# Attention with the gated outputs kept feature by token, and each slot's work in another order

## The diff under test

The output matmul now takes the values as weights, written twice side by side, and streams the turned weights, so the output stands with the 64 features (twice) on the partitions and the 128 queries along them. The gates for this layout are turned on TensorE, stored to DRAM and loaded back, each gate's row repeated over 64 partitions, per head. VectorE multiplies output and gates; the four transposes are gone. The softmax weights are divided by their sum on ScalarE before they are turned. The low part of the gated output and the doubled values are made on GpSimd. The output weights come in three slots instead of one load. In each slot the scores come first on TensorE, the maximum first on VectorE, and on ScalarE the exponential ahead of the copy of the weights, the normalisation, and the high parts of queries and keys.

```diff
-WEIGHTS_AFTER, INVERTED_AFTER, OUTPUT_AFTER, TURNED_AFTER, PROJECTED_AFTER = 1, 2, 3, 4, 5
+WEIGHTS_AFTER, OUTPUT_AFTER, SPLIT_AFTER, PROJECTED_AFTER = 1, 3, 4, 5
+GATE_SLOTS, WO_SLOTS, VALUE_SLOTS = 2, 3, 4
...
+            def load_gates(h, columns, sem_):
+                rows_ = gates_dram[h * E:(h + 1) * E, columns].rearrange("(c e) q -> e c q", e=2)
+                for e in range(2):
+                    sp.dma_start(gT[e * PD:(e + 1) * PD, h % GATE_SLOTS, :, columns],
+                                 rows_[e].partition_broadcast(PD)).then_inc(sem_, 16)
...
+            def gated_low(unit):          # GpSimd
+                pool.wait_ge(s["uT_sb"], unit + 1)
+                pair, side = unit // 2 % 2, unit % 2
+                nc.gpsimd.tensor_tensor(uT_lo[:, pair, :, side, :], uT_f[:, unit % 2, :, :],
+                                        uT_hi[:, pair, :, side, :].bitcast(F32), ALU.subtract).then_inc(s["uT_low"], 1)
...
@@ ScalarE, slot t
-                    i = t - TURNED_AFTER
+                    i = t - SPLIT_AFTER
...
-                        nc.scalar.copy(uT_hi[:, i // 2 % 2, :, i % 2, :], bank[3 + i % 2][:].rearrange("p (c t) -> p c t", c=CH))
-                    if t == T_HEAD1 and not first:
-                        high_parts(b * PAIRS + hp, 1)
-                    if t == T_HEAD0 and not ending:
-                        high_parts(b * PAIRS + hp + 1, 0)
+                        nc.scalar.copy(uT_hi[:, i // 2 % 2, :, i % 2, :], uT_f[:, i % 2, :, :]).then_inc(s["uT_sb"], 1)
+                    if t < UNITS:
+                        act.wait_ge(s["s_max"], base + t + 1)
+                        ...
+                        nc.scalar.activation(probs[:, t % 2, :], bank[t % 2][:], ACT.Exp, bias=smax[:, t:t + 1],
+                                             accum_out=ssum[:, t:t + 1]).then_inc(s["s_exp"], 1)
                     i = t - WEIGHTS_AFTER
...
                         nc.scalar.copy(pT[:, i % 2, :], bank[2][:]).then_inc(s["pT_ready"], 1)
                     if t < UNITS:
-                        (the exponential stood here)
+                        act.wait_ge(s["sum_inverted"], base + t + 1)
+                        nc.scalar.mul(probs[:, t % 2, :], probs[:, t % 2, :], srec[:, t:t + 1]).then_inc(s["s_normal"], 1)
                     if t == T_HEAD1 and not first:
+                        high_parts(b * PAIRS + hp, 1)
                         keys_again(b * PAIRS + hp, 1)
                     if t == T_HEAD0 and not ending:
+                        high_parts(b * PAIRS + hp + 1, 0)
                         keys_again(b * PAIRS + hp + 1, 0)
@@ VectorE, slot t
+                    if t < UNITS:
+                        dve.wait_ge(s["s_mm"], base + t + 1)
+                        nc.vector.tensor_reduce(smax[:, t:t + 1], bank[t % 2][:], AX, ALU.max, negate=True)\
+                          .then_inc(s["s_max"], 1)
                     i = t - OUTPUT_AFTER
...
-                        nc.vector.scalar_tensor_tensor(u_sb[:, i % 2, :, :], o, srec[:, i % UNITS:i % UNITS + 1], g,
-                                                       ALU.mult, ALU.mult).then_inc(s["u_ready"], 1)
-                    i = t - TURNED_AFTER
...
-                        nc.vector.tensor_tensor(uT_lo[...], bank[3 + i % 2][...], uT_hi[...], ALU.subtract)
+                        nc.vector.tensor_tensor(uT_f[:, i % 2, :, :], o, gT[:, h % GATE_SLOTS, :, st * P:(st + 1) * P], ALU.mult)\
+                            .then_inc(s["u_ready"], 1)
                     if t < UNITS:
-                        (the maximum stood here)
+                        dve.wait_ge(s["s_exp"], base + t + 1)
+                        nc.vector.reciprocal(srec[:, t:t + 1], ssum[:, t:t + 1]).then_inc(s["sum_inverted"], 1)
                     if t == T_HEAD1 and not first:
                         low_parts(b * PAIRS + hp, 1)
@@ TensorE, slot t
+                    (the two matmuls of the scores, first in the slot)
                     i = t - OUTPUT_AFTER
...
                         for j in range(ST):
-                            last = nc.tensor.matmul(bank[5][:, 0:PD], pT[:, i % 2, j * P:(j + 1) * P],
-                                v_all[:, 2 * hpi + head, j, :], start=j == 0, stop=j == ST - 1)
-                    i = t - TURNED_AFTER
-                        transpose4(bank[3 + i % 2], [u[:, c * P:(c + 1) * P] for c in range(CH)])
+                            v = v_twice[:, (2 * hpi + head) % VALUE_SLOTS, j, :, :].rearrange("p a r -> p (a r)")
+                            last = nc.tensor.matmul(output_bank(i)[:, 0:P], v, pT[:, i % 2, j * P:(j + 1) * P],
+                                                    start=j == 0, stop=j == ST - 1)
+                    i = t - WEIGHTS_AFTER
+                        pe.wait_ge(s["s_normal"], base + i + 1)
+                        transpose4(bank[2], [probs[:, i % 2, j * P:(j + 1) * P] for j in range(ST)])
                     i = t - PROJECTED_AFTER
                     (the projection, then the next pair's matmuls)
-                    (the scores and the transposes of the weights stood here)
```

More of the change, by code:

```diff
@@ L127, in build @@
         wlo = sb("wlo", [P, NW * 512], F32R)
-        wo = sb("wo", [P, H, CH * D])
+        wo = sb("wo", [P, WO_SLOTS, CH * D])
         wsel = sb("wsel", [P, 2 * H * E])
@@ L235, in build @@
         pT = sb("pT", [P, 2, S])
-        u_sb = sb("u_sb", [P, 2, E, PD])
+        uT_f = sb("uT_f", [P, 2, CH, P])
         uT_hi = sb("uT_hi", [P, 2, CH, 2, P], F32R)
         uT_lo = sb("uT_lo", [P, 2, CH, 2, P], F32R)
+        goT = sb("goT", [P, S])
+        gT = sb("gT", [P, GATE_SLOTS, CH, S])
+        v_twice = sb("v_twice", [P, VALUE_SLOTS, ST, 2, PD])
+        gates_dram = nc.dram_tensor("gates_dram", (P, S), F32).ap()
         step_banks = [bank[i][0:KEYS, :] for i in range(2)]
@@ L272, in w_loaded, with wo_loaded, gT_loaded, output_bank @@
             return s["w_loaded_odd" if c % 2 else "w_loaded_even"]
+        def wo_loaded(h):
+            return s[("wo_loaded_0", "wo_loaded_1", "wo_loaded_2")[h % WO_SLOTS]]
+        def gT_loaded(h):
+            return s["gT_odd" if h % GATE_SLOTS else "gT_even"]
+        def output_bank(i):
+            return bank[3 if i % 2 else 5]
         def known(m):
@@ L326, in _, with load_wo, store_gates @@
                 load_chunk(c)
-            sp.dma_start(wo[:].rearrange("p a d -> p (a d)"), ins["wo"]).then_inc(s["loaded_last"], 16)
+            def load_wo(h):
+                sp.dma_start(wo[:, h % WO_SLOTS, :], ins["wo"][:, h * CH * D:(h + 1) * CH * D]).then_inc(wo_loaded(h), 16)
+            def store_gates(i, columns):
+                sp.wait_ge(s["goT_ready"], i + 1)
+                sp.dma_start(gates_dram[:, columns], goT[:, columns]).then_inc(s["go_stored"], 16)
+            def load_gates(h, columns, sem_):
[3 more added lines that the diff above has]
+                                 rows_[e].partition_broadcast(PD)).then_inc(sem_, 16)
+            for h in range(WO_SLOTS):
+                load_wo(h)
+            known_tokens = slice(0, KNOWN * P)
+            for i, columns in enumerate((known_tokens, LAST_TOKENS)):
+                store_gates(i, columns)
+                sp.wait_ge(s["go_stored"], 16 * (i + 1))
+                for h in range(GATE_SLOTS):
+                    load_gates(h, columns, gT_loaded(h) if i else s["gT_known"])
+            for h in range(H):
+                if h + WO_SLOTS < H:
+                    sp.wait_ge(s["wo_split"], h + 1)
+                    load_wo(h + WO_SLOTS)
+                if h + GATE_SLOTS < H:
+                    sp.wait_ge(s["u_ready"], ST * (h + 1))
+                    load_gates(h + GATE_SLOTS, slice(0, S), gT_loaded(h))
             for i, part in enumerate(TILE_HALVES):
@@ L605, in _, with output_high, output_low, value_sum @@
             rstd(LN_X1, LAST)
-            def split_output(h):
+            def output_high(h):
+                pool.wait_ge(wo_loaded(h), 16 * (h // WO_SLOTS + 1))
+                copy(whi[:, h * CH * D:(h + 1) * CH * D], wo[:, h % WO_SLOTS, :]).then_inc(s["wo_high"], 1)
+            def output_low(h):
                 part = slice(h * CH * D, (h + 1) * CH * D)
-                own.done(copy(whi[:, part], wo[:, h, :]))
-                nc.gpsimd.tensor_tensor(wlo[:, part], wo[:, h, :], whi[:, part].bitcast(F32), ALU.subtract)\
+                pool.wait_ge(s["wo_high"], h + 1)
+                nc.gpsimd.tensor_tensor(wlo[:, part], wo[:, h % WO_SLOTS, :], whi[:, part].bitcast(F32), ALU.subtract)\
                     .then_inc(s["wo_split"], 1)
-            for h in range(H):
+            def value_sum(h):
+                twice = v_twice[:, h % VALUE_SLOTS, :, :, :]
+                if h >= VALUE_SLOTS:
+                    pool.wait_ge(s["o_mm"], ST * (h - VALUE_SLOTS + 1))
+                own.count(copy(twice[:, 0:KNOWN, :, :], v_all[:, h, :, :].unsqueeze(2).to_broadcast([P, KNOWN, 2, PD])))
                 pool.wait_ge(s["vm_ready"], h + 1)
```

(99 more changed lines are left out.)

30 lines of the change are left out of this document (11 added, 19 removed).

## The computation

```python
def _gate(x, Wsel):                      # 16 heads, 8 experts a head, 2 chosen
    s = sigmoid(einsum('bsd,hed->bhse', x, Wsel))
    ...
    return s * mask

def _moe_attn(x, Wq, Wk, Wv, Wo, Wsel_v, Wsel_o):
    q = _rope(einsum('bsd,hdp->bhsp', x, Wq))          # p = 64
    k = _rope(einsum('bsd,hdp->bhsp', x, Wk))
    gv = _gate(x, Wsel_v)
    v = einsum('bsd,bhse,hedp->bhsp', x, gv, Wv)
    att = softmax(einsum('bhsp,bhtp->bhst', q, k) / sqrt(64), axis=-1)
    o = einsum('bhst,bhtp->bhsp', att, v)
    go = _gate(x, Wsel_o)
    return einsum('bhsp,bhse,hepd->bsd', o, go, Wo)
```

## The kernel as it stood

| what | value |
|---|---|
| time, median of 3 runs | 714.42 us (714.32 to 714.58) |
| profiled execution, its own time | 714.72 us |
| its span (core 7, the slowest) | 712.9 us (all cores 710.6 to 712.9) |
| TensorE, VectorE busy | 596.5 us (84%), 645.4 us (91%) |
| ScalarE, GpSimd busy | 516.2 us (72%), 311.5 us (44%) |
| first and last maximum of a unit (64 units) | 473.4 and 683.9 us, so 3.34 us a slot |
| exponential of a unit and the read of its sum (ScalarE) | 0.69 us, 0.20 us; the next operation starts 0.80 us after the exponential |
| copy of the turned weights (ScalarE) | 0.59 us; the exponential behind it starts 0.48 us after its start |
| scaling by gates, low part of the output, maximum (VectorE) | 0.75, 0.69 and 0.68 us |
| exponential to exponential, slots 6 to 7 and 0 to 1 | 3.33 us, 3.45 us |
| mean granted TensorE clock | 0.990 to 0.995 of full speed |

### One profiled run, no edit

The page is one execution under the profiler, slowest core; times in us unless marked ns, Lnnn a source line. Parts: engine busy times, 40 slices in busy tenths (PEclk is TensorE's granted clock), DMA queues, the critical chain, the costliest instruction groups (busy, mean ns, idle before and its releaser), DMA issues.

```text
span 712.8 us, 18188 instructions; the slowest of 8 cores (710.6 to 712.9 us)
## 1 busy us (share of the span) xinstructions
PE 596.5 (84%) x3997; PEld 477.9 (67%) x3997; DVE 645.4 (91%) x5456; ACT 516.2 (72%) x2194; POOL 311.5 (44%) x590
## 2 busy tenths in 40 slices
PE   4466657899986789997679999779999999999996
PEld 2344445666654566665456666658999999999986
DVE  2799999999999999999999999789888888888866
ACT  2788888788887888888778888446576676675742
POOL 1454453667664266666426666425304214215001
PEclk9999999999999999999999999979999999999998
DMA  4122217000000000000000000000000000000000
GB/s 108 32 75 75 61 30 252 1 3 2 1 2 1 3 1 2 2 2 2 2 0 2 2 2 2 1 1 1 2 1 1 2 1 1 1 2 2 1 2 16
DMA packets 5819, 12.53 MB, mean 18 GB/s; under 512 B 976, under 2 KB 2640, under 8 KB 5584
## 3 DMA queue, kind: packets, MB, share of 16 engines
q1 hardware_dynamic: 5712, 11.37, 5.8%
HBM read 11.10 MB, written 0.26 MB: 16 GB/s over the span
## 4 chain that ended last, share of the span: by engine, by line
DVE 55%; PE 37%; POOL 3%; issue 2%; ACT 2%; DMA 1%; POOLq 0%; DVEq 0%; ACTq 0%
DVE terms L1009 10%; PE bank L1279 9%; DVE terms L976 9%; DVE bank L986 8%; PE bank L1585 8%; DVE k_scores L1001 7%; PE bank L1612 6%; DVE terms L989 6%; DVE terms L996 5%; DVE coeffs L1014 4%; PE bank L1625 2%; PE bank L1626 2%; PE bank L1392 2%; PE bank L1539 2%; PE bank L1443 2%
## 5 line engine op out<-in xcount | busy, mean ns | idle before, releaser
L1372 PE MATMUL bank<-base_scores,raw 32*32 32x31 f32 (+15 forms) x896 | 131.2, 230 | 85.0 <-DVE raw L996 69.4
L1372 PEld LDWEIGHTS bank<-base_scores,raw 32*32 32x32 f32 x896 | 79.2, 135 | 157.8 <-DVE raw L996 141.3
L714 ACT ACTIVATE bank<-k_scores,shift 32x32 f32<-32x32 f32 x448 | 140.0, 313 | 53.2 <-DVE k_scores L1001 38.9
L723 ACT ACTIVATE k_scores<-bank,coeffs 32x31 f32<-32x31 f32 (+1 forms) x448 | 121.4, 271 | 16.2 <-PE bank L1372 5.9
L1009 DVE CUSTOM_DVE_ANT_0 terms<-k_scores,bank 32x32 f32<-32x32 f32 x446 | 113.5, 254 | 1.6 <-ACT k_scores L723 0.4
L1001 DVE SCALAR_TENSOR_TENSOR k_scores<-bank,score,shift 32x1 f32<-32x1 f32 x447 | 91.0, 204 | 0.0
L976 DVE CUSTOM_DVE_ANT_0 terms<-k_scores,bank 32x32 f32<-32x32 f32 x447 | 88.7, 198 | 0.0
L989 DVE CUSTOM_DVE_ANT_0 terms<-k_scores,bank 32x32 f32<-32x32 f32 x447 | 80.2, 179 | 0.0
L450 POOL TENSOR_TENSOR vm<-vm 128x256 f32<-128x256 f32 (+1 forms) x32 | 19.1, 597 | 132.3 <-DVE vm L1112 131.0
L996 DVE CUSTOM_DVE_ANT_0 terms<-coeffs,bank 32x32 f32<-32x32 f32 x448 | 76.3, 170 | 0.0
L865 ACT COPY pT<-bank 128x512 f32<-128x512 f32 x64 | 37.4, 585 | 53.6 <-PE bank L1279 53.3
(11 more groups left out here) (254 smaller groups left out, 1729.1 us busy)
## 6 DMA issues: line engine op xcount, KB each, us to landing
wraw<-in_wsplit SPq DMA_DIRECT2D x21, 256.0 KB, 2.8
wo<-in_wo SPq DMA_DIRECT2D x1, 4096.0 KB, 17.3
rows<-in_rows SPq DMA_DIRECT2D x1, 320.0 KB, 4.9
xs<-in_x SPq DMA_DIRECT2D x1, 256.0 KB, 3.6
w<-in_w SPq DMA_DIRECT2D x1, 256.0 KB, 5.8
out<-probs SPq DMA_DIRECT2D x2, 128.0 KB, 1.8
attn_rows<-in_attn_rows SPq DMA_DIRECT2D x1, 128.0 KB, 4.6
wsel<-in_wsel SPq DMA_DIRECT2D x1, 128.0 KB, 4.7
```

The lines of the kernel that those rows point to most:

```text
L714: nc.scalar.activation(by_slot(e_row[n % 2]), row(m, u), ACT.Exp, bias=shift[:, n % 2:n % 2 + 1], scale=-1.0, accum_out=z_row[n % 2]).then ...
L723: nc.scalar.activation(key_block(m)[:, u, after(u):], column_bank[:, 0:ROWS - after(u)], ACT.Identity, scale=coeffs[:, m % 2, 1, c:c + 1]) ...
L1372: nc.tensor.matmul(column_bank[:, 0:ROWS - after(u)], raw[:, n % 4, 0:1].to_broadcast([KEYS, KEYS]), base_scores[:, m % 2, after(u):ROWS], ...
```

## On the chip

The edit cost 2.2% of the run time.

| | before | after |
|---|---|---|
| time, median | 714.5 us | 730.7 us (729.4 to 731.1) |
| ratio, 95% interval | | 1.0224 (1.0206 to 1.0242) |
| span of the core shown | 712.9 us | 728.5 us |
| first to last maximum of a unit | 210.5 us | 225.9 us |
| what follows the last maximum | 29.0 us | 29.6 us |

A forecast was written before the change was run, and what follows sets the result against it. The prediction took the longer ScalarE and VectorE chain between exponentials, no longer TensorE alone, to bound the attention. Transitions +12 us, last pair -3, start and drain +1, stated as about +9: 723 us, range 703 to 735.

The forecast's parts named there:

- Taking four transposes out of each slot relieves TensorE, and it stops setting the pace: Attention, TensorE: dropping the gated output's transposes saves about 0.38 us a slot, 3.0 us a pair.
- The output matmul over 128 columns costs nothing more: Attention, TensorE: streaming 128 columns for 64 adds nothing, as eight passes of about 0.12 us look paced by weight loads.
- Exponential to exponential 5.1 us in slots 6 and 0: ScalarE then VectorE, through high parts, low parts and next maximum: 5.1 us, where before it took 3.3 to 3.5.
- The rotation delays the next maximum: Slots 3 and 5: projections come after the scores on TensorE, so the 1.6 us rotation delays the next maximum.
- 28.5 us a pair, 1.8 us more than before: Attention, one pair of heads: 10.1 us, two slots of 2.3 and about 13.8 make 28.5, up from 26.7.
- the two long slots: Slots 0 and 6 of a pair, with high and low parts in the chain: 10.1 us together.
- the two behind them: The slots following slots 0 and 6 in a pair: 2.3 us each.
- slots 1 to 5: Rest of a pair, near TensorE's pace of 3.2 us with the last rotation behind: about 13.8 us.
- Seven transitions cost 12 us: Attention, from pair to pair: the 1.8 us more a pair, over seven transitions, costs 12 us.
- the last pair wins back 3: Last pair of heads: being without the transitions' longer chains, it gains 3 us.
- start and drain cost 1: The start, and GpSimd's subtraction (1.28 us) in the drain: together 1 us added.
- the slack of two buffers absorbs the chains: 691 us: Attention rival: buffer slack hides the longer chains, TensorE holds 23.7 us a pair, kernel 691 us; faster given 0.25.

## Afterwards

### Why the prediction was right, and where its sum was short

The main cause of the outcome (730.7 us for 714.5) is one chain in two of the eight slots of every pair of heads. ScalarE makes the high parts of the next queries and keys at the end of its slot; VectorE makes the low parts from them, ahead of its next maximum; the next exponential waits for that maximum. With only the low parts moved behind the next maximum (and in those slots the inversion of the sums ahead of the gated output) the kernel took 711.5 us, 19.2 us less, and with the high parts moved forward on ScalarE alone 716.6 us. Part of those 19.2 us is TensorE's clock, which fell behind the waits: matmuls whose result nobody reads, put into the waits of the changed kernel, took it from 730.7 to 724.0 us, and added to the kernel with the low parts moved they gained nothing that stands clear of the noise (710.7 for 711.5 us, both at 0.9944 of the kernel before). On the slowest core the chain is worth 8.2 us of the loss and the clock 7.9.

Point by point:

- *Slower, 723 us, range 703 to 735.* Right in direction, and 7.7 us short of the measured 730.7; the forecast loss was 9 us, the measured one 16.2. The range held because it was wide enough for the missing clock term, which was not foreseen.
- *Taking four transposes out of each slot relieves TensorE, and it stops setting the pace.* Right: TensorE's busy time fell by 13.8 us in all, and in the attention it is busy 22.95 of 27 us where it was busy for all of it. Between the transposes of slot 2 and slot 6 it still runs without a pause.
- *The output matmul over 128 columns costs nothing more.* Nearly: its eight passes take 1.05 us for 1.00, about 0.05 us a slot or 3 us over 64 units, on an engine that no longer set the pace.
- *Exponential to exponential 5.1 us in slots 6 and 0.* Right: 5.13 and 5.27 us. Two small misses cancel: the next operation starts 0.68 us behind the exponential and not 0.80, and the normalisation takes 0.63 us and not 0.55.
- *The rotation delays the next maximum.* Right in kind: the exponential behind it waits 1.75 to 1.96 us for the maximum. Its own price was not tried apart. In slots 2 to 5 TensorE runs without a pause, so only the last rotation, ahead of slot 6, is sure to count; at full clock these four slots took 13.63 us, less than the 14.55 of before.
- *28.5 us a pair, 1.8 us more than before.* This is the step that failed, in its size. The pair beginning at 566.01 us took 30.19 us. The one pair of six whose clock stayed at 1.00 took 28.59 us, as forecast; the other five took 30.14 to 30.19. At full clock its parts hold as well: the two long slots took 10.40 us (10.1 forecast), the two behind them 4.56 (4.6), slots 2 to 5 13.63. For these the forecast had 13.8 under the name of "slots 1 to 5", though slot 1 was already among the two behind; and they took 3.08, 4.14, 2.28 and 4.13 us, so that only their sum is near four slots of TensorE's pace, which is partly luck. The missing term is the clock: the sum took slots 1 to 5 at TensorE's full pace, and in those five pairs it fell to the lower level behind the waits (0.53 over 3.6 us where it was read), 1.58 us a pair and 7.9 in all. Before the change TensorE did not pause there. Throwaway matmuls in the waits brought the clock to 1.00 and 6.7 us back; the forecast was short by 7.7. A second, smaller error is the pair before: 210.5 us over 63 slots gave 26.7 us, an average with the cheaper last pair in it, where the pairs in question took 27.22. The chain cost 1.37 us a pair and not 1.8, 8.2 us in all.
- *Seven transitions cost 12 us, the last pair wins back 3, start and drain cost 1, together +9.* These terms add up to 10, or 10.6 with 7 x 1.8 = 12.6, and not to 9. Measured from the exponential of slot 1 to that of the next pair, the seven transitions cost 8.6 us at full clock; from slot 1 on the last pair took 2.3 us less (14.55 us for 16.83); the first slot took 1.2 us more (3.64 for 2.47), and what follows the last maximum 0.6 us more. That is 8.1 us without the clock, where the forecast said 9, and 16.0 with it; the first maximum came 0.4 us earlier, which leaves the 15.6 us between the two spans. So the transitions were overpriced by 3.4 us and the other terms underpriced by 1.5; that 8.1 is near the 9 forecast is in part luck of these errors and of the addition.
- *On the other side, the slack of two buffers absorbs the chains: 691 us.* It did not. Even with the low parts moved a pair takes 26.80 us, not 23.7; ScalarE is then busy 22.65 of 27 us, and the exponential still waits for maxima behind a rotation. What would free it was not tried.

The added passes were a rival explanation: normalisation on ScalarE, low parts on GpSimd, gates by DMA. All of them are in the kernel that took 711.5 us, so none makes the loss. No instruction is shown waiting for the gates' transfers, though DMA is busy 47% in the window. They can bind when the order is put back: with TensorE's old order and the high parts ahead of the exponential the new layout took 745.5 us. The scores then stood behind a projection that waits for GpSimd's low parts (19.4 us of waiting between 480 and 690 us) and behind the next pair's matmuls, which wait for VectorE; which of the two costs how much is open. The new order on the old layout took 763.0 us, with one more pass between exponential and maximum than the change has, and a clock below 1.00 in most windows. Layout and order depend on each other; neither alone is the improvement, and both together, with one pair of operations moved, are 0.56% faster than before (interval 0.41 to 0.70).

### What to carry to other kernels

When an engine's work is moved out of the way, write down the loop that is left from one instance of the central operation to the next, across all in-order queues, and include the side jobs of the slots that have them. A job that needs another engine's fresh result belongs behind the operation whose input is already there: here two operations of 0.69 us placed ahead of a ready maximum cost 19 us in all, the clock's part among them. Once TensorE no longer sets the pace, count what its clock does behind the new pauses, and price the stretch behind them at the lower level.

### What the runs showed of the hardware

The clock did not answer to the same pauses in the same way. In the changed kernel TensorE paused 1.17, 0.99 and 1.89 us between 556 and 568 us and then ran at 0.53 for 3.6 us. One pair later it paused 1.18, 0.99 and 1.89 us, and the matmul of 512 columns behind them still took 0.40 us:

```profile
598.13 0.66 PE L1358 MATMUL bank<-ident,probs 128*128 128x128 f32 x4 [1.89 <-ACT probs L946]
...
599.57 0.40 PE L1620 MATMUL bank<-wlo,XThi 128*128 128x512 f32 x1
```

On the other seven cores three of these six pairs show the drop. Filling the pauses kept 1.00 in every window from 500 to 699 us.

The record of the clock is not to be trusted in the scan. Three 256-column matmuls there, in the kernel before, where the window from 300 to 330 us has a recorded clock of 1.00:

```profile
300.80 0.58 PE L1392 MATMUL bank<-whi,XThi 128*128 128x256 f32 x1
301.18 0.41 PE L1392 MATMUL bank<-wlo,XThi 128*128 128x256 f32 x1
301.39 0.41 PE L1392 MATMUL bank<-whi,XTlo 128*128 128x256 f32 x1
```

The last two start 0.21 us apart, which is 256 columns at 1.2 GHz; the same shape in the attention starts every 0.12 us. In the run with throwaway matmuls core 0 has a recorded clock of 0.50 in that window and its neighbour 1.00, and the mean durations of these matmuls are the same on both, 582 and 415 ns:

```profile
300.00:330.00 30.00, 28.08 (x162) 20.61 (x162) 29.81 (x349) 25.39 (x132) 18.14 (x33) 0.50 0.01 2
```

So the spacing of matmuls of one shape is the surer reading. By it TensorE runs at the lower level in this stretch of the scan, where VectorE is busy 29.81 of the 30 us; what that costs was not tried.
